# One transpose for both tiles' token stacks, and the bias sums folded to eight rows by VectorE

### What does this kernel compute?

```python
# x (8, 256, 1024): eight sequences, each with one adapter of eight
base  = einsum('bsi,oi->bso', x, weight) + bias              # first layer
y     = base + scale[:, None, None] * lowrank(x, adapter_id) # rank 16
gate  = einsum('bsd,ed->bse', y, gate_w)                     # 8 experts, top 2, softmax
out   = einsum('bsd,od->bso', y, base_w) + base_b
out  += 2.0 * sum over the two experts of w_e * (y @ lora_A[e].T) @ lora_B[e].T
return x + out
```

### What was edited?

The stacks of a sequence's two tiles lie side by side in one 128-column `s_tok`, 64 rows each (48 of the adapter, 16 of bias), and are transposed by one product inside P1; both products with the first block of `c_st` follow two steps later. The bias, held as 128 rows of partial sums, is folded to 8 rows in four steps (a DMA moves the upper half of the rows down, VectorE adds), split by ScalarE and VectorE, and loaded into `c_st`; before, GpSimd split the 128 rows and TensorE summed them with ones. SyncE issues these loads ahead of the operands that it brings back. The transpose of the first tile's weighted part moves from the second step of P4 to the end of P2, the stack products from behind P2 to behind P4, and the orders on ScalarE and VectorE change.

```diff
+            def move_rows(n):
+                rows = P >> (n + 1)
+                if n:
+                    sp.wait_ge(s_fold, n)
+                sp.dma_start(folding[0:rows, :], bsum[rows:2 * rows, :]).then_inc(s_moved, 16)
 ...
+            sp.wait_ge(s_tg, 4 * (NJ - 1))
+            sp.wait_ge(s_bacc, NB * 2 * KT)
+            move_rows(0)
             sp.wait_ge(s_free, NB * QP + NB)
             load_c(lambda part: as_f32(p_hl[0:R, part, :]))      # now six loads
             for part in (HI, LO):
                 sp.dma_start(p_dram[part], ...)
+            move_rows(1)
             sp.wait_ge(s_clo, 7)
             sp.dma_start(wc_raw[:, 0:SIDE], lbf[:, 0:SIDE]).then_inc(s_lbf, 16)
 ...
+            move_rows(2)
+            move_rows(3)
+            sp.wait_ge(s_bparts, 2)
+            for h in range(TPB):
+                for part in (HI, LO):
+                    row = h * HALF_ROWS + LC_ROWS + part * BROWS
+                    sp.dma_start(as_f32(c_st[row:row + BROWS, :]), as_f32(p_hl[0:BROWS, part, :])).then_inc(s_brows, 16)
 
             def bring_back(operand):
 ...
# GpSimd
-            pool.tensor_copy(p_hl[:, HI, :], bsum[:]).then_inc(s_bparts, 1)
-            pool.wait_ge(s_bparts, 1)
-            pool.tensor_tensor(p_hl[:, LO, :], bsum[:], as_f32(p_hl[:, HI, :]), ALU.subtract).then_inc(s_bparts, 1)
# ScalarE
             g_block_high(7)
-            bias_high(0)
-            bias_high(1)
+            act.wait_ge(s_fold, 4)
+            act.wait_ge(s_pst, 32)
+            act.wait_ge(s_c, 16 * TPB * len(STACK_P))
+            split_high(act, p_hl[0:BROWS, HI, :], bsum[0:BROWS, :]).then_inc(s_bparts, 1)
 ...
-                copy_stack(t)
                 token_stack_high(t + 1)
-                exp_gap(t)
-                copy_stack(t + 1)
+                copy_stacks(b)
                 act.wait_ge(s_prod, NP * b + P1 + 1)
 ...
                 act.activation(c21, half_sums(A_BANK), ACT.Copy).then_inc(s_p1, 1)
-                exp_gap(t + 1)
-                if b == 0:
-                    weighted_high(t)
+                exp_gap(t)
                 if b < B - 1:
                     x_high(b + 1, A11)
                     x_high(b + 1, A21)
+                exp_gap(t + 1)
+                weighted_high(t)
+                if b < B - 1:
                     act.wait_ge(s_prod, NP * b + P2 + 1)
                     x_high(b + 1, A12)
-                if b:
-                    weighted_high(t)
-                if b < B - 1:
                     act.wait_ge(s_prod, NP * b + P4 + 1)
                     x_high(b + 1, A22)
# VectorE
+            def fold_bias_sums(n):
+                rows = P >> (n + 1)
 ...
+                dve.tensor_tensor(bsum[0:rows, :], bsum[0:rows, :], folding[0:rows, :], ALU.add).then_inc(s_fold, 1)
 ...
             row_tile_low(6, 0)
+            fold_bias_sums(0)
             for n, quadrant in enumerate((A11, A21, A12, A22)):
                 x_low(0, n, quadrant)
-            even_tile_low(6)
+            g_block_low(6)
+            fold_bias_sums(1)
+            even_tile_sums(6, between=lambda: fold_bias_sums(2))
             row_tile_low(7, 1)
             g_block_low(7)
-            bias_low(0)
-            bias_low(1)
+            fold_bias_sums(3)
+            dve.wait_ge(s_bparts, 1)
+            split_low(dve, p_hl[0:BROWS, LO, :], bsum[0:BROWS, :], p_hl[0:BROWS, HI, :]).then_inc(s_bparts, 1)
 ...
                 routing(t)
-                routing(t + 1)
 ...
                 dve.tensor_tensor(c12, half_sums(B_BANK), c21, ALU.add).then_inc(s_u2, 1)
-                if b == 0:
-                    weighted_low(t)
+                routing(t + 1, between=lambda: weighted_low(t))
                 if b < B - 1:
                     x_low(b + 1, 0, A11)
                     x_low(b + 1, 1, A21)
+                weighted_low(t + 1)
+                if b < B - 1:
                     x_low(b + 1, 2, A12)
 ...
# TensorE
-                    if q == MT - 1 and b == 0:
 ...
-                        bias_sums(0)
-                        bias_sums(1)
-                    if q == MT - 1 and b == 1:
-                        bias_sums(2)
 ...
-                first_block(t + 1, between=[(2, lambda: transpose_stack(t)), (5, lambda: first_stack_product(t))])
+                first_block(t + 1)
 ...
-                product(b, P1, A_BANK, True, between=[(1, lambda: transpose_stack(t + 1)), (3, lambda: first_stack_product(t + 1))])
+                product(b, P1, A_BANK, True, between=[(1, lambda: transpose_stacks(b)), (3, lambda: first_stack_products(b))])
 ...
-                product(b, P2, A_BANK, False)
+                product(b, P2, A_BANK, False, between=[(3, lambda: transpose_weighted(t))])
+                if b:
+                    pe.wait_ge(s_side21, b)
+                product(b, P4, D_BANK, True)
                 stack_product(0, A_BANK, *half_cols[1], skip=SIDE)
-                if b:
-                    pe.wait_ge(s_side21, b)
-                product(b, P4, D_BANK, True, between=[(1, lambda: transpose_weighted(t))])
                 stack_product(1, D_BANK, *half_cols[1], skip=SIDE)
                 pe.wait_ge(s_lwl, t + 1)
                 expert_products(0, wide1, A_BANK).then_inc(s_x11, 1)
```

More of the change, by code:

```diff
@@ L62 @@
 LC_ROWS = len(STACK_P) * R
-ONE_ROWS = (64, 96)
-STACK = ONE_ROWS[-1] + 1
+BROWS = 8
+HALF_ROWS = LC_ROWS + 2 * BROWS
+STACK = TPB * HALF_ROWS
+assert STACK == P
 T_BANK, W_BANK = 6, 7
@@ L150, in adaln_ffn @@
         ident = sb("ident", [P, P], F32R)
-        s_tok = sb("s_tok", [P, STACK + 1], F32R)
+        s_tok = sb("s_tok", [P, STACK], F32R)
         stack = sb("stack", [STACK, 2, P], F32R)
@@ L170, in adaln_ffn, with rows_of_tile @@
         t1, b12, t2, t3, t4 = (tmp[:, n, :] for n in range(5))
+        folding = tmp[:].rearrange("p n w -> p (n w)")[:, 5 * HALF - W:5 * HALF]
+        def rows_of_tile(h):
+            return slice(h * HALF_ROWS, (h + 1) * HALF_ROWS)
         p_dram = nc.dram_tensor("p_dram", [2, P, W], F32).ap()
@@ L201, in adaln_ffn @@
         s_bparts = sem("bias_products_in_parts")
-        s_bias = sem("bias_summed")
-        s_bhi = sem("bias_high")
-        s_blo = sem("bias_ready")
+        s_moved = sem("bias_rows_moved")
+        s_fold = sem("bias_rows_folded")
+        s_brows = sem("bias_rows_ready")
         s_const = sem("constants_ready")
@@ L212, in adaln_ffn @@
         s_bzero = sem("bias_sums_cleared")
-        s_zero = sem("stack_and_c_preset")
+        s_zero = sem("stack_preset")
         s_as = sem("lora_a_slot_ready")
@@ L350, in load_c @@
             def load_c(p_rows):
-                for n, part in enumerate(STACK_P):
-                    sp.dma_start(as_f32(c_st[n * R:(n + 1) * R, :]), p_rows(part)).then_inc(s_c, 16)
+                for h in range(TPB):
+                    for n, part in enumerate(STACK_P):
+                        row = h * HALF_ROWS + n * R
+                        sp.dma_start(as_f32(c_st[row:row + R, :]), p_rows(part)).then_inc(s_c, 16)
+            def move_rows(n):
[3 more added lines that the diff above has]
+                sp.dma_start(folding[0:rows, :], bsum[rows:2 * rows, :]).then_inc(s_moved, 16)
             spill_first(0)
@@ L368, in _ @@
             load_row_tile(6, rows_of(7))
-            sp.wait_ge(s_zero, 1)
+            sp.wait_ge(s_tg, 4 * (NJ - 1))
+            sp.wait_ge(s_bacc, NB * 2 * KT)
+            move_rows(0)
             sp.wait_ge(s_free, NB * QP + NB)
@@ L444, in _ @@
             pool.wait_ge(s_ident, 1)
-            step(pool.memset(as_f32(c_st[LC_ROWS // 32 * 32:ONE_ROWS[0], :]), 0.0))
-            step(pool.memset(as_f32(s_tok[:]), 0.0))
-            pool.memset(as_f32(s_tok[:, ONE_ROWS[0]:STACK:ONE_ROWS[1] - ONE_ROWS[0]]), 1.0).then_inc(s_zero, 1)
+            step(pool.memset(as_f32(stack[:]), 0.0))
+            pool.memset(as_f32(s_tok[:]), 1.0).then_inc(s_zero, 1)
             def right_sum_parts(n, j, raw, operand):
@@ L497, in _ @@
             lora_a_slot(0)
-            pool.wait_ge(s_bacc, NB * 2 * KT)
-            pool.wait_ge(s_pst, 32)
-            pool.wait_ge(s_c, 16 * len(STACK_P))
-            pool.tensor_copy(p_hl[:, HI, :], bsum[:]).then_inc(s_bparts, 1)
-            pool.wait_ge(s_bparts, 1)
-            pool.tensor_tensor(p_hl[:, LO, :], bsum[:], as_f32(p_hl[:, HI, :]), ALU.subtract).then_inc(s_bparts, 1)
             first_sum_parts(3)
@@ L578, in tile_high @@
                     operand_high(mt, 2, B22)
[L580 to L585, removed]
             def p_high(b):
@@ L599, in left_sum_high, with token_stack_high @@
                 split_high(act, s_hl[n][:, HI, :, :], quadrants[raw_of_s[n]]).then_inc(s_shi, 1)
+            def token_stack_high(t):
+                act.wait_ge(s_first, t + 1)
+                col = t % TPB * HALF_ROWS
+                src = ps[CONV_BANK[t % TPB]][:, 0:R].unsqueeze(1).to_broadcast([P, 2, R])
```

(95 more changed lines are left out.)

### What does the profiler show before the change?

One profiled execution on the slowest core, in us unless ns is written; L12 is line 12 of the kernel. 1 busy time (PEld: TensorE's weight loads), 2 busy tenths in 40 slices (PEclk: granted clock), 3 DMA queues, 4 the chain that ended last, 5 costly groups with the idle time before them and its releaser, 6 DMA issues.

```text
span 345.6 us, 5151 instructions
## 1 busy us (share of the span) xinstructions
PE 340.9 (99%) x1896; PEld 312.2 (90%) x1896; DVE 220.5 (64%) x569; ACT 100.4 (29%) x230; POOL 96.4 (28%) x101
## 2 busy tenths in 40 slices
PE   8999999999999999999999999999999999999995
PEld 7999999999999998899899899899889889989984
DVE  4997898975964287638456555673763753845722
ACT  6563104042043231513312323321431331341110
POOL 3002603722958561500500410230050050050000
PEclk9999999999999999999999999999999999999999
DMA  8951488273161497160151043034035016012002
GB/s 253 288 193 62 159 309 264 96 281 141 61 189 38 157 419 305 61 206 4 61 138 73 30 126 114 3 117 154 1 112 158 0 69 202 1 62 88 0 31 93
DMA packets 20733, 44.21 MB, mean 128 GB/s; under 512 B 4579, under 2 KB 12003, under 8 KB 20452
## 3 DMA queue, kind: packets, MB, share of 16 engines
q1 hardware_dynamic: 20274, 43.72, 36.9%
q10 hardware_dynamic: 434, 0.16, 0.2%
HBM read 27.54 MB, written 16.64 MB: 128 GB/s over the span
## 4 chain that ended last, share of the span: by engine, by line
PE 93%; DMA 3%; DVE 3%; ACT 0%; issue 0%; DVEq 0%; SPq 0%
PE ps L1080 37%; PE ps L1001 26%; PE ps L1033 12%; PE ps L992 8%; PE ps L1061 6%; DMA x_raw<-xT 3%; PE ps L1045 2%; PE ps L973 1%; DVE s L253 1%; DVE x L253 1%; PE ps L1057 0%; PE ps L1010 0%; PE ps L1042 0%; DVE o_sb L907 0%; ACT x L250 0%
## 5 line engine op out<-in xcount | busy, mean ns | idle before, releaser
L1001 PE MATMUL ps<-wf_hl,wc_hl 128*128 128x456 f32 (+1 forms) x504 | 89.4, 339 | 0.0
L1001 PEld LDWEIGHTS ps<-wf_hl,wc_hl 128*128 128x128 f32 x504 | 82.7, 188 | 6.4
L1033 PE MATMUL ps<-g,x 128*128 128x264 f32 x384 | 49.8, 285 | 0.0
L1033 PEld LDWEIGHTS ps<-g,x 128*128 128x128 f32 x384 | 48.7, 188 | 0.7
L1080 PE MATMUL ps<-back,s 128*128 128x456 f32 x192 | 45.0, 370 | 0.0
L1080 PEld LDWEIGHTS ps<-back,s 128*128 128x128 f32 x192 | 35.6, 188 | 4.5
L717 DVE SCALAR_TENSOR_TENSOR bsum<-wf_hl,bc,bsum 128x456 f32<-128x456 f32 (+1 forms) x48 | 35.5, 787 | 0.5 <-DVE tmp L793 0.2
L1080 PE MATMUL ps<-back,x 128*128 128x456 f32 x144 | 33.8, 370 | 0.0
L479 POOL TENSOR_TENSOR x_raw<-x_raw 128x512 f32<-128x512 f32 x8 | 10.3, 1291 | 77.3 <-DVE x L253 77.3
L250 ACT ACTIVATE s<-x_raw 128x512 fp32r<-128x512 f32 x32 | 19.2, 627 | 40.7 <-POOL x_raw L483 21.1
L1080 PEld LDWEIGHTS ps<-back,x 128*128 128x128 f32 x144 | 26.5, 188 | 2.6
(11 more groups left out here) (103 smaller groups left out, 448.8 us busy)
## 6 DMA issues: line engine op xcount, KB each, us to landing
x_raw<-xT SPq DMA_DIRECT2D x8, 1024.0 KB, 5.5
back<-t_dram SPq DMA_DIRECT2D x7, 912.0 KB, 8.4
t_dram<-stg SPq DMA_DIRECT2D x2, 2280.0 KB, 7.6
out<-o_sb SPq DMA_DIRECT2D x16, 256.0 KB, 2.1
out<-o_sb SPq DMA_DIRECT2D x16, 228.0 KB, 2.0
wc_raw<-wc SPq DMA_DIRECT2D x6, 512.0 KB, 3.5
wf_raw<-wf SPq DMA_DIRECT2D x5, 580.0 KB, 5.3
t_dram<-stg SPq DMA_DIRECT2D x2, 912.0 KB, 4.9
```

The source lines that it names most:

```text
L1001: ins = pe.matmul(block_sums(q, b), wc_hl[q % 2][:, a, k * P:(k + 1) * P], wf_moving[b][:, m, k, :], start=(k == 0 and n == 0), stop=(k == ...
L1033: ins = pe.matmul(ps[CONV_BANK[h]][:, 0:CW], x[:, 2 * h + i % 2, a, i // 2, :], g[:, m, i, :], start=(i == 0 and n == 0), stop=False, skip ...
```

### How fast was the old version?

| what | value |
|---|---|
| time, median of 3 runs | 346.75 us (346.63 to 346.80) |
| profiled execution, its own time | 347.44 us |
| profiled execution, span | 345.6 us |
| TensorE matmul busy | 340.9 us (99%) |
| VectorE, ScalarE, GpSimd busy | 220.5, 100.4, 96.4 us |
| mean granted TensorE clock | 0.999 |
| VectorE, bias term of 456 columns, mean | 0.787 us |
| VectorE, split of 512 columns, mean | 0.70 us |
| three loads of `c_st`, issue on SyncE in all | 1.86 us |

### What was predicted before the run?

The prediction took TensorE to bound the kernel. Expert products 4.5 us later (bias products' gain inside), less 0.4 us for seven later transposes, made it 4.1 us slower: 350.8 us, range 347.8 to 353.0.

### Faster or slower?

Run time went up by 2.7%.

| what | before | after |
|---|---|---|
| time, median of 6 runs | 346.77 us (346.46 to 347.04) | 356.01 us (354.89 to 357.33) |
| ratio, 95% interval | | 1.027 (1.0256 to 1.0284) |
| profiled execution, its own time | 347.44 us | 355.74 us |
| profiled execution, span | 345.6 us | 354.0 us |
| TensorE matmul busy | 340.9 us (99%) | 341.5 us (96%) |

The kernel became 2.7% slower, 9.2 us. TensorE's waits by weight load (PEld), after: line, who released it, us in total, times, longest.

The account below looks back on a forecast made before the run.

Parts of the forecast that it names:

- TensorE is the bound: Whole kernel: TensorE busy 340.9 of 345.6 us; work leaving its queue shortens the end, any wait on it lengthens it.
- In the later sequences it waited for nothing: Sequences 1 to 7: the later routing still fits, weighted parts coming about 2 us before their products.
- the expert products would wait for the next x's landing: Sequence 0: products wait for the landing, two splits, an exponential, and the high and low split, about 2.0 us in all.
- x lands 22 us after the issue of the stored operands: Sequence 0: x queues behind the operands brought back, landing 22.2 us after their issue before; now near 140.5.
- the size of one term: Before the operands' issue: bias fold, two splits and four row loads put it near 118.5, against 115.91 before.
- the last fold follow the first block of the last tile: Bias fold: its last step follows the first block of the last tile, done at 110.23.
- three steps at 1.2 to 1.6: Bias chain: the fold and two splits of 1,160 columns, estimated at 1.2 to 1.6 us each.
- instead of 4.5: Sequence 0: expert products start near 142.5, 4.5 us later than before, the bias products' time already inside.
- the 0.06 of one stack transpose: Each sequence: one of two stack transposes leaves TensorE, its gap 0.06 us; eight of them 0.5.
- instead of 0.4: Sequences 1 to 7: 0.4 us gained from the seven later transposes, subtracted from the 4.5 us delay.
- the 1.5 named: TensorE's whole gain, 1.5 us: bias products 0.63 and 0.41, eight stack transposes 0.5.
- 350.8: Whole kernel: forecast time 350.8 us, 4.1 us slower; slower by over 0.2% given 0.86.

### Why was the prediction wrong?

The main cause of the 9.2 us is one wait in the first sequence, made by the new order on ScalarE and made longer by the bias fold. ScalarE's program has the splits of the next sequence's x ahead of the split of the weighted expert part; and that x lands late, because SyncE issues 6.4 MB of stored operands ahead of it only when the bias has been folded. TensorE stood 6.4 us before the expert products, at 146.36 us instead of 137.98. With the weighted parts put ahead of x in that sequence alone the kernel took 349.2 us instead of 356.0; with the fold alone left out (and 120 of the 128 bias rows with it), 350.6; with both edits, 344.1, against 346.7 for the kernel before. So the order costs 6.5 to 6.8 us, the fold 5.1 to 5.4, and the rest of the change brings 2.6. Each of the two costs by itself: with the order put right, the late operands still held TensorE 2.8 us at the first product that needs one.

Point by point:

- That TensorE is the bound, and that a wait on it reaches the end, held: of the 8.4 us by which the expert products came late nothing was regained later. A wait of 1.55 us for the first of the stored operands, a little earlier, cost nothing of its own, since TensorE then waited for x all the same. In the later sequences it waited for nothing, as forecast.
- That the expert products would wait for the next x's landing, two splits, an exponential and the two splits of the weighted part, 2.0 us in all, held: 1.85 us from landing to products.
- That x lands 22 us after the issue of the stored operands held (22.1). Issuing four of the operands before the bias made x land 5.7 us earlier while x's own issue did not move.
- The step that failed is the size of one term: the fold was to put the operands' issue near 118.5 us; it was 122.4. The prediction let the last fold follow the first block of the last tile, done at 110.23; it started at 114.92. The time before it was not added up: VectorE idled 4.7 us for the second move, issued right behind two stores of 580 KB, and 1.9 for the third, so the identity was added to tile 6, the last but one, at 111.4 instead of 107.5 us and with it everything up to the last fold came late. That the stores made the second move late is read from their order in the queue; no run moved them. The steps behind were sized rightly: the last fold and the two splits took 4.6 us, where three steps at 1.2 to 1.6 make 3.6 to 4.8 (the fold 2.00 beside a GpSimd sum, the ScalarE split 1.18, the VectorE split 1.36), and the four row loads 2.6 for 2.5. The sum itself does not give 118.5: from 110.23 its terms make at most 117.5. Against the stated 118.5 the issue came 3.9 us late, and these carry through to the products one to one: 8.4 us later instead of 4.5.
- A term was missing: the granted clock. After the wait it was 0.60 for 3.6 us, and the stretch from the products to the end of the sequence took 1.04 us longer. The Trainium skill, TensorE: Matmul & The Clock Gate, Part 1, says that the default state is throttled and that activity releases the throttle; the trace agrees (1.00 up to the first wait in this stage, 0.60 behind the long one).
- The gain was forecast too small: a later sequence became 0.14 us shorter, not the 0.06 of one stack transpose. By the rows the rest is the first block, which is no longer cut into three pieces (5.80 us in one, before 4.01 + 1.14 + 0.73 = 5.88). That is 1.0 us over seven sequences instead of 0.4. The whole gain of what is neither fold nor order is 2.6 us, against the 1.5 named. Added up, 350.8 + 3.9 for the later operands + 1.0 behind the products - 0.6 for the shorter sequences is 355.1; the other 0.9 is how far the two profiled executions lay from their medians.
- What the late fold did beside this was not seen: VectorE reached the second token stack late. In the changed kernel TensorE stood for the first operand at that place. With four operands issued ahead of the bias and the weighted parts put ahead of x, a wait of 1.8 us for the stack was left, and the kernel took 347.2 us; with the fold left out and the weighted parts first it was gone.

Not settled: the fold was taken out with its moves only as a whole, and which of its four steps matters most was not tried. Nor is it settled why the granted clock falls behind some waits and not behind others: the new order put alone into the kernel before made TensorE wait 2.8 us at a clock that stayed at 1.00 and cost 2.9 us, while without the fold the same order cost 6.5, of which an estimated 2.8 are slow clock (6.0 us at 0.50 and 0.54).

### What carries over to other kernels?

A transfer that must follow megabytes in a queue comes late when they do: here x landed 22 us after the issue of the 6.4 MB ahead of it, before and after the change, so whatever delays their issue delays the last one behind them; follow a new chain up to that issue step by step, with the landing of each small move behind the large stores ahead of it. A special order for the first pass of a loop is often there for a wait that only the first pass has: read which transfer it avoids before making it like the others. And six cheap products of the bound engine (1.0 us) can be a better price than a chain across DMA and VectorE that it later has to wait for.

### What did the runs show of the hardware?

VectorE's fold of 64 rows by 1,160 columns took 1.39 us and that of 16 rows 1.35: fewer rows saved nothing.

A VectorE operation with two operands in SBUF and a GpSimd sum that reads SBUF did not overlap here. After the change, the split of 8 rows took 1.36 us and GpSimd's 512-column sum that began beside it 2.51 instead of its usual 1.29:

```profile
118.16 2.51 POOL L509 TENSOR_TENSOR x_raw<-x_raw 128x512 f32<-128x512 f32 x1
118.17 1.36 DVE L262 TENSOR_TENSOR p_hl<-bsum,p_hl 8x1160 fp32r<-8x1160 f32 x1 [1.24 <-ACT p_hl L259]
```

With the fold left out, when GpSimd's sum and the split both began at 111.41, the split took 2.50 and the sum 1.28: close to one after the other each time. The Trainium skill, SBUF — State Buffer, section "SBUF: two separate sides", calls the port pair that the two share an exclusive lock, held by whichever starts first for the whole instruction. These durations agree; which of the two started first can't be read from starts 0.01 us apart. Which one lost mattered: with the weighted parts put first the split took 2.50 instead of 1.36, which is 1.1 of the 1.7 us by which the operands went out later (124.08 instead of 122.37).

The granted clock did not follow the length of a wait alone: a wait of 1.55 us for the first operand was followed by 0.55 and 0.50 for 2.9 us, while the profiled execution with four operands issued ahead of the bias had waits of 1.5 and 2.0 us and a mean granted clock of 1.0 over its span (its three other executions 0.995), and the kernel before with the new order alone had 1.00 behind a wait of 2.8 us.
